# A transformer block on one core: the order of the work where a phase opens and where one ends

**Profile.** One profiled execution on the slowest core, in us unless ns is written; L12 is line 12 of the kernel. 1 busy time (PEld: TensorE's weight loads), 2 busy tenths in 40 slices (PEclk: granted clock), 3 DMA queues, 4 the chain that ended last, 5 costly groups with the idle time before them and its releaser, 6 DMA issues.

```text
span 1987.7 us, 32178 instructions
## 1 busy us (share of the span) xinstructions
PE 1784.8 (90%) x11513; PEld 1061.6 (53%) x11514; DVE 1316.7 (66%) x2934; ACT 827.5 (42%) x1140; POOL 980.9 (49%) x631
## 2 busy tenths in 40 slices
PE   5989989989987299995699999999999999999998
PEld 2333434334333299995455656556565465554654
DVE  5767787887876377775765666657656477565760
ACT  2645555655644044442153251442524424244242
POOL 1134354354255244444357385473863737737464
PEclk7889988988988699998799999999999999999999
DMA  6547536537542555554100100101001010010100
GB/s 113 91 128 138 87 111 139 92 108 136 86 159 95 228 207 211 215 213 134 41 2 1 44 1 11 33 1 43 1 12 33 2 43 1 9 35 1 33 1 11
DMA packets 81440, 151.52 MB, mean 76 GB/s; under 512 B 11638, under 2 KB 55318, under 8 KB 75420
## 3 DMA queue, kind: packets, MB, share of 16 engines
q1 hardware_dynamic: 77980, 141.12, 27.2%
q0 software_dynamic: 3072, 8.39, 1.3%
q10 hardware_dynamic: 256, 0.26, 0.1%
HBM read 84.47 MB, written 39.85 MB: 63 GB/s over the span
## 4 chain that ended last, share of the span: by engine, by line
PE 42%; POOL 4%; DVE 3%; issue 1%; ACT 1%; DMA 0%; POOLq 0%; DVEq 0%; SPq 0%
PE a_psO L729 12%; PE a_psS L715 11%; PE a_psO L752 6%; PE a_psM L689 5%; PE a_psS L677 4%; PE a_psS L742 3%; POOL a_k_tok L362 2%; POOL a_q_tok L362 2%; PE a_psS L661 2%; ACT a_probs L480 1%; DVE a_junk L546 1%; POOL a_oT L385 1%; DVE a_alibi L623 0%; DVE a_qL L536 0%; DVE a_turned L554 0%
## 5 line engine op out<-in xcount | busy, mean ns | idle before, releaser
L397 POOL TENSOR_TENSOR a_probs<-a_probs 128x1024 f32<-128x1024 f32 x144 | 341.8, 2402 | 300.1 <-PE a_psO L729 300.1
L546 DVE CUSTOM_DVE_ANT_0 a_junk<-a_psM,a_alibi 128x512 bf16<-128x512 f32 x512 | 333.3, 689 | 198.9 <-PE a_psM L689 195.6
L1330 DVE TENSOR_REDUCE f_n_tok<-f_psR 128x1 f32<-128x512 f32 x512 | 324.9, 682 | 99.6 <-PE f_psR L1563 97.3
L480 ACT ACTIVATE a_probs<-a_psS 128x1024 f32<-128x1024 f32 x256 | 248.9, 1024 | 271.4 <-PE a_psS L715 270.7
L1274 ACT ACTIVATE f_probs<-f_psS 128x1024 f32<-128x1024 f32 x256 | 247.9, 1023 | 189.1 <-PE f_psS L1582 187.6
L729 PE MATMUL a_psO<-a_probs,a_v 128*32 128x512 f32 x2048 | 244.0, 597 | 0.0
L1563 PE MATMUL f_psR<-f_kP,f_qP 48*128 48x512 f32 x512 | 163.6, 538 | 48.6 <-DVE f_n_tok L1330 34.1
L1563 PEld LDWEIGHTS f_psR<-f_kP,f_qP 48*128 48x128 f32 x512 | 65.1, 201 | 231.1 <-issue 105.9
L1595 PE MATMUL f_psO<-f_probs,f_v 128*32 128x512 f32 x1024 | 150.6, 663 | 0.3 <-ACT f_probs L1274 0.3
L689 PE MATMUL a_psM<-a_kH,a_qH 64*128 64x512 f32 x512 | 122.6, 474 | 29.0 <-DVE a_n_tok L546 28.8
L1142 POOL TENSOR_TENSOR f_oT<-f_oT,f_rsum 128x512 f32<-128x512 f32 x31 | 39.7, 1281 | 201.9 <-DVE f_rsum L1343 201.9
(11 more groups left out here) (212 smaller groups left out, 3547.4 us busy)
## 6 DMA issues: line engine op xcount, KB each, us to landing
w_w_high<-w_parts SPq DMA_DIRECT2D x23, 1024.0 KB, 5.4
w_w_low<-w_parts SPq DMA_DIRECT2D x23, 1024.0 KB, 7.5
sorted_rows<-f_zeros SPq DMA_DIRECT2D x6, 1408.0 KB, 5.6
f_kP<-f_high SPq DMA_DIRECT2D x64, 128.0 KB, 5.6
f_qP<-f_high SPq DMA_DIRECT2D x64, 128.0 KB, 7.3
f_w_raw<-in_L_ffn_W SPq DMA_DIRECT2D x16, 512.0 KB, 5.4
w_parts<-f_w_high SPq DMA_DIRECT2D x16, 512.0 KB, 2.7
w_parts<-f_w_low SPq DMA_DIRECT2D x16, 512.0 KB, 4.3
```

What stands on the lines that cost most here:

```text
L397: nc.gpsimd.tensor_tensor(slots, slots, probs[:, first - GRP:first - GRP + 2, :], ALU.add).then_inc(added.sem, 1)
L480: nc.scalar.activation(probs[:, slots, :], psS[:, 2 * p:2 * p + 2, :], ACT.Exp).then_inc(exp_done.sem, 1)
L546: nc.vector.tensor_tensor_reduce(out=junk[:, a, :], in0=psM[:, a, :], in1=alibi[:, h, :], scale=1.0, scalar=-3.0e38, op0=ALU.add, op1=ALU.max,
L1330: nc.vector.tensor_reduce(n_tok[:, c, column:column + 1], psR[:, ring_bank("max", batch, u), :], AX.X, ALU.max, negate=True).then_inc(max_ ...
```

**Starting point.**

| | before |
|---|---|
| median of 3 runs | 1988.62 us (1988.22 to 1990.94) |
| the profiled execution's own time | 1989.43 us |
| its span | 1987.7 us |
| mean granted clock of TensorE | 0.941 |
| busy: TensorE (PE) | 1784.8 us, 90% |
| VectorE (DVE) | 1316.7 us, 66% |
| GpSimd (POOL) | 980.9 us, 49% |
| ScalarE (ACT) | 827.5 us, 42% |
| plain attention, routing, experts, rotary attention | about 0 to 662, 662 to 680, 680 to 927, 930 to 1988 us |

**Reference program.**

```python
x = L0_attn_x                                    # 8 x 512 x 256
xn = _layernorm(x, axis=-1)
x = x + attn_ref(xn, Wq, Wk, Wv, Wo) + ffn_ref(xn, ...)

def attn_ref(x, Wq, Wk, Wv, Wo):                 # 16 heads of 64, 4 key heads
    q, k = q * cos + rotate_half(q) * sin, k * cos + rotate_half(k) * sin
    attn = einsum('bhqd,bhkd->bhqk', q, k) / sqrt(64) + slopes * rel
    return (softmax(attn) @ v) @ Wo

def ffn_ref(src, ...):                           # 16 heads of 16
    attn = softmax(q @ k * scale) @ v @ Wo + bo
    x = layer_norm(src + attn, ln1_g, ln1_b)
    keys = (x @ router_w + router_b)[..., 0]
    expert_idx = remainder(floor(keys), 4)
    y = relu(x @ W1[e] + b1[e]) @ W2[e] + b2[e]  # e is the row's expert
    return layer_norm(x + y, ln2_g, ln2_b)
```

**Change tried.** In the normalizations of the plain attention the addition of epsilon to the variances moves from VectorE to GpSimd, right ahead of the power (`raise_aggregate` in place of `aggregate_rows` and `raise_variance`). In the tables of extras the turned maxima stand behind the projection or the output of their period. In the last batch GpSimd does three scatters and the bias rows ahead of the first normalization and the power ahead of the other five scatters; VectorE does the dots and the second search for experts in other periods, and TensorE counts the seventh batch's rows in period (3, 2) instead of (3, 0). The next batch's x is normalized three rows and one row at a time instead of two and two. The slots of the first two tiles of the experts are read one phase earlier.

At the opening of the rotary attention Wk and Wv are loaded and split first, x's parts come ahead of Wq's, the 16 slope rows are made in three places (four, four, and eight between rotations), GpSimd clears two buffers only once the normalized x is there, and TensorE waits only for the identity. In the preparation of a rotary batch one maximum and four output products change places.

```diff
...
     PREPARE = [("proj", n) for n in range(8)] + [("k", 0), ("proj", 8), ("k", 1), ("proj", 9), ("q", 0), ("proj", 10),
-                                                 ("q", 1), ("max", 0), ("proj", 11), ("out", 4), ("max", 1),
+                                                 ("q", 1), ("max", 0), ("proj", 11), ("max", 1), ("out", 4),
                                                  ("max", 2), ("q", 2), ("out", 4), ("max", 3), ("out", 4),
...
         w_low = ctx.enter_context(nc.semaphore("a_w_low"))
-        STAGED, LOADS, WO_LOADS = 6 * 16, 4 * 16, 2 * GRP * 16
+        STAGED, KV_LOADS, WO_LOADS = 5 * 16, 2 * 16, 2 * GRP * 16
         x_in = sig("x_in", 1, step=16)
...
             sp.dma_start(xn[:, :, :], rows[0]).then_inc(x_in.sem, 16)
-            sp.dma_start(idn[:, :], ident).then_inc(staged, 16)
+            sp.dma_start(idn[:, :], ident).then_inc(idn_in, 16)
+            sp.dma_start(wkv[:, :, 0:KV * HD], Wk.rearrange("(c p) n -> p c n", p=P)).then_inc(kv_in, 16)
+            sp.dma_start(wkv[:, :, KV * HD:], Wv.rearrange("(c p) n -> p c n", p=P)).then_inc(kv_in, 16)
             sp.dma_start(positions, key_rows[1].partition_broadcast(P)).then_inc(staged, 16)
...
                 sp.dma_start(const_rows[HD * a:HD * a + 3, :], key_rows).then_inc(staged, 16)
-            sp.dma_start(wkv[:, :, 0:KV * HD], Wk.rearrange("(c p) n -> p c n", p=P)).then_inc(loads, 16)
-            sp.dma_start(wkv[:, :, KV * HD:], Wv.rearrange("(c p) n -> p c n", p=P)).then_inc(loads, 16)
+            sp.dma_start(wq[:, :, :], Wq.rearrange("(c p) n -> p c n", p=P)).then_inc(q_in, 16)
             sp.dma_start(rope_t[:, :, :, :].rearrange("p k t n -> p (k t) n"),
-                         rope.rearrange("k (t p) n -> p (k t) n", p=P)).then_inc(loads, 16)
-            sp.dma_start(wq[:, :, :], Wq.rearrange("(c p) n -> p c n", p=P)).then_inc(loads, 16)
+                         rope.rearrange("k (t p) n -> p (k t) n", p=P)).then_inc(rope_in, 16)
             heads = Wo.rearrange("(q e a d) n -> e a d q n", e=GRP, a=2, d=HALF)
...
             norm.raise_aggregate(pool, 0)
+            pool.wait_ge(xn_done.sem, xn_done.at(0, TT - 1))
             nc.gpsimd.memset(n_tok[:, :, :], 0.0).then_inc(cleared, 1)
...
             o_taken.grant(act)
-            act.wait_ge(staged, STAGED)
-            act.wait_ge(cleared, 3)
-            for a in range(2):
-                row = slice(HD * a, HD * a + 3)
-                nc.scalar.copy(kN[row, :], const_rows[row, :]).then_inc(rows_made, 1)
...
-            act.wait_ge(loads, LOADS)
-            for high, whole in ((wkvH, wkv), (wqH, wq)):
-                nc.scalar.copy(high[:, :, :], whole).then_inc(w_high, 1)
+            act.wait_ge(kv_in, KV_LOADS)
+            nc.scalar.copy(wkvH[:, :, :], wkv).then_inc(w_high, 1)
             for c in range(KC):
...
                 nc.scalar.copy(xH[:, c, :], psS[:, c, :]).then_inc(xH_done.sem, 1)
+            act.wait_ge(q_in, 16)
+            nc.scalar.copy(wqH[:, :, :], wq).then_inc(w_high, 1)
+            act.wait_ge(staged, STAGED)
+            act.wait_ge(cleared, 3)
+            for a in range(2):
+                row = slice(HD * a, HD * a + 3)
+                nc.scalar.copy(kN[row, :], const_rows[row, :]).then_inc(rows_made, 1)
             prepare(0)
...
+            def slope_rows(heads):
+
+                for h in heads:
+                    nc.vector.tensor_scalar(alibi[:, h, :], positions, slope_cols[:, h:h + 1], None,
+                                            ALU.mult).then_inc(alibi_made, 1)
+
             def prepare(b, before=None):
...
                 for kind, n in PREPARE:
+                    if before is None and (kind, n) == ("max", 0):
+                        dve.wait_ge(alibi_made, H)
+                        dve.wait_ge(slopes_set, 2 * TT)
                     if kind == "proj":
                         rotate(b, n)
+                        if before is None and n < NB - TT:
+                            slope_rows([NB - TT + n])
                     elif kind in "kq":
...
             norm.apply(dve, 0, xn, xn, xn_done)
+            dve.wait_ge(kv_in, KV_LOADS)
+            dve.wait_ge(w_high, 1)
+            nc.vector.tensor_tensor(wkvL[:, :, :], wkv, wkvH[:, :, :], ALU.subtract).then_inc(w_low, 1)
             dve.wait_ge(staged, STAGED)
-            for h in range(H):
-                nc.vector.tensor_scalar(alibi[:, h, :], positions, slope_cols[:, h:h + 1], None,
-                                        ALU.mult).then_inc(alibi_made, 1)
-            dve.wait_ge(alibi_made, H)
-            dve.wait_ge(slopes_set, 2 * TT)
-            dve.wait_ge(loads, LOADS)
-            for i, (low, whole, high) in enumerate(((wkvL, wkv, wkvH), (wqL, wq, wqH))):
-                dve.wait_ge(w_high, i + 1)
-                nc.vector.tensor_tensor(low[:, :, :], whole, high[:, :, :], ALU.subtract).then_inc(w_low, 1)
+            slope_rows(range(4))
             for c in range(KC):
...
                 nc.vector.tensor_tensor(xL[:, c, :], psS[:, c, :], xH[:, c, :], ALU.subtract).then_inc(xL_done.sem, 1)
+            slope_rows(range(4, NB - TT))
+            dve.wait_ge(q_in, 16)
+            dve.wait_ge(w_high, 2)
+            nc.vector.tensor_tensor(wqL[:, :, :], wq, wqH[:, :, :], ALU.subtract).then_inc(w_low, 1)
+            dve.wait_ge(rope_in, 16)
             prepare(0)
...
             sums_ps.grant(pe)
-            pe.wait_ge(staged, STAGED)
-            pe.wait_ge(ones_made, 1)
-            pe.wait_ge(rows_made, 2)
+            pe.wait_ge(idn_in, 16)
             reader = {"proj": rot_half, "v": v_done, "k": kL_done, "q": qL_done, "n": qN_done, "x": xL_done,
...
                 t, i, w = rotated(n)
+                if b == 0 and n % TT == 0 and n < 2 * TT:
+                    pe.wait_ge(w_low, n // TT + 1)
                 high, low = (wkvH, wkvL) if i is None else (wqH, wqL)
...
                 transpose(0, "x", c, c)
-            pe.wait_ge(w_low, 2)
             prepare(0)
+            pe.wait_ge(ones_made, 1)
+            pe.wait_ge(rows_made, 2)
             pe.wait_ge(wo_in, WO_LOADS)
...
     HALVES = (slice(0, FB), slice(FB, P))
-    EXTRAS = {(0, 1): [("maxima", 1), ("v", 1)], (1, 0): [("proj", 0)], (1, 1): [("maxima", 2), ("proj", 1)],
-              (1, 2): [("proj", 2)], (1, 3): [("proj", 3)], (2, 0): [("out", 0)], (2, 1): [("maxima", 3), ("out", 1)],
+    EXTRAS = {(0, 1): [("v", 1), ("maxima", 1)], (1, 0): [("proj", 0)], (1, 1): [("proj", 1), ("maxima", 2)],
+              (1, 2): [("proj", 2)], (1, 3): [("proj", 3)], (2, 0): [("out", 0)], (2, 1): [("out", 1), ("maxima", 3)],
               (2, 3): [("out", 2)], (3, 0): [("out", 3)], (3, 1): [("maxima", 0)], (3, 3): [("v", 0)]}
-    LAST_EXTRAS = {(0, 1): [("maxima", 1), ("v", 1)], (1, 0): [("out", 0)], (1, 1): [("maxima", 2), ("out", 1)],
+    LAST_EXTRAS = {(0, 1): [("v", 1), ("maxima", 1)], (1, 0): [("out", 0)], (1, 1): [("out", 1), ("maxima", 2)],
                    (1, 2): [("out", 2), ("counts", 0)], (1, 3): [("out", 3)], (2, 1): [("maxima", 3)],
-                   (3, 0): [("counts", 1)]}
+                   (3, 2): [("counts", 1)]}
     TURNED = {(0, 3): [("rows", 0, 0), ("rows", 1, 2)]}
...
-                norm1.raise_variance(pool, b)
+                norm1.raise_aggregate(pool, b)
                 pool.wait_ge(norm1.rstd_done.sem, norm1.rstd_done.at(b, 0))
...
                 if more:
-                    norm0.raise_variance(pool, b + 1)
+                    norm0.raise_aggregate(pool, b + 1)
                 if before:
...
                     low_part(b + 1, 1)
+                if not more:
+                    scatter_rows(0, 0, 3)
+                    add_bias_to_rows(b)
                 normalize(b, 0)
...
                 else:
-                    scatter_rows(0, 0, 8)
-                    norm1.raise_variance(pool, b - 1)
-                    add_bias_to_rows(b)
+                    norm1.raise_aggregate(pool, b - 1)
+                    scatter_rows(0, 3, 8)
                 normalize(b, 1)
...
                 elif at == (0, 3):
-                    norm0.apply(dve, b + 1, xn, xn, xn_done, rows=(2, 3))
+                    norm0.apply(dve, b + 1, xn, xn, xn_done, rows=(3,))
                 elif at == (1, 0) and before:
...
                 elif at == (0, 1):
-                    norm0.aggregate_rows(dve, b + 1)
+                    norm0.aggregate(dve, b + 1)
                 elif at == (0, 2):
-                    norm0.apply(dve, b + 1, xn, xn, xn_done, rows=(0, 1))
+                    norm0.apply(dve, b + 1, xn, xn, xn_done, rows=(0, 1, 2))
                 elif at == (1, 0) and before:
...
                     turn_sums(b - 1, QUADS - 1)
+                elif at == (0, 2):
+                    weigh_rows(b - 2, (0, 1))
                 elif at in ((1, 3), (2, 1), (3, 1)):
...
                     invert_sums(b - 1, QUADS - 1)
-                elif at == (0, 3):
-                    weigh_rows(b - 2)
```

(16 more changed lines are left out.)

**After the run.** Run time went down by 1.6%.

| | before | after |
|---|---|---|
| median | 1988.42 us (1981.38 to 1990.94, 4 runs) | 1952.69 us (1949.57 to 1956.04, 4 runs) |
| ratio | | 0.9839 (95%: 0.9821 to 0.9858) |
| profiled execution, its span | 1989.43, 1987.7 us | 1956.04, 1954.2 us |
| mean granted clock of TensorE | 0.941 | 0.953 |
| first exponentials of the last plain batch | 569.22 | 547.10 |

The last five rows are starts in the two timelines, and their differences tell where the 33.5 us between the two spans came from: 22.1 us were gained before the last plain batch began, 5.0 us were lost again in that batch and the places behind it, 2.1 us came from there to the end of the experts, 6.7 us from the opening of the rotary attention, and 7.6 us from its batches. These shares are of one execution of each kernel, and hold only roughly for the medians.

What follows compares the result with a forecast made beforehand. TensorE is busy for 90% of the span, so only stretches where it stands can save: 6 (last batch) + 1 (slots) + 6 (opening) + 1.5 (steady batches) = 14.5 us, giving 1974 us, 8 times in 10 between 1967 and 1981.

Steps and rivals of the forecast that it cites:

- a term of 1.5 us: Steady plain batches: VectorE loses two 0.17 us additions a batch, TensorE fills a few waits with a projection; 1.5 us in all.
- The strongest way to a slower kernel: Plain batches: maxima behind a projection reach scores late by DMA; 24 waits of 1 us give 1998 us; slower: 0.02.
- The last batch: Last plain batch: pause before the second count goes, about 9 us with the low clock; 6 us counted as arriving.
- The pause of 8.25 us before the second count: Last plain batch: TensorE's stand while VectorE awaits GpSimd's power 4.99 us, then scales for 5.01 us; should go.
- the end of GpSimd's scatters: Last plain batch: scatters end at 655.4, the phase's last power follows; their end moves only about 4 to 5 us.
- The opening: Rotary attention's opening: projections start about 9 us earlier, part returns between the rotations; 6 us remain.
- 9 were forecast: Rotary opening: clearing, four slope rows and short Wk and Wv split rearranged, so projections start about 9 us earlier.
- 3 were forecast: Rotary opening: eight slope rows at 0.4 us return between rotations and the clearing meets other VectorE work.
- The swap of a maximum with four output products: Listed under steady batches: swapping a maximum with four output products only trades their order; 0 us.
- The slots read earlier: Before the experts' phase: slots read earlier may give 1 us more.

**Why the prediction was wrong.**

The prediction was 1974 us, with 1967 to 1981 as its range; the kernel takes 1952.69 us instead of 1988.42 (ratio 0.9839). Faster was right, and 14.5 us were less than half of it.

**The main cause was a term of 1.5 us that is worth some 18 by the runs and 22 by the profiles.** The prediction took the additions of epsilon at 0.17 us each and called the steady batches nearly untouched. In six batches the addition took 1.78 us, because it stood until a bias addition of GpSimd was over (ends at 408.23 and 408.20 us), and TensorE, whose maxima waited behind it, then ran for ten microseconds at a granted clock of 0.51. The last quad of a batch, four of its 16 periods, took 21.1 us, and takes 15.4 us now. The profiles show 22.1 us gained before the last plain batch began; the execution of the kernel before that was profiled, at 1989.43 us, was near the slow end of its range, which began at 1971.84 us. With the additions alone moved, the kernel took 1966.68 us beside 1983.99 for the kernel before (0.9908), at the full clock in those quads. With the additions left on VectorE and GpSimd's power put ahead of its bias addition, so that the two no longer met there, it took 1966.41 us (0.9918). So the meeting of the two additions cost the time, not VectorE's work. In the trace of before it could be seen: these additions took 170 ns at least, 172 ns in the median and 1784 ns at most.

The Trainium skill, in the page "SBUF — State Buffer", section "Who interferes with whom", says that a VectorE instruction of the tensor_scalar kind can take the ports that it shares with GpSimd, and that whoever comes first keeps them for the whole instruction while the other stands still. The addition is such an instruction, and its end 0.03 us behind GpSimd's agrees.

**The gain was larger in that quad than over the batch.** Of 5.7 us a batch kept 3.2: GpSimd, with nearly the same work in a shorter batch, became late with the power of the next batch, VectorE waited 1.76 us, and TensorE's eight transposes took 1.94 us instead of 1.06. The kernel with the additions alone moved shows it too (a wait of 1.45 us; the two periods around it took 12.1 us, against 9.4 before and 12.6 after), so most of it is no effect of the other parts. Where the additions stayed on VectorE and only the meeting was avoided, the two periods took 11.1 us, so the moved addition is not the only reason either.

**The strongest way to a slower kernel did not come.** The fear was that the maxima, turned behind a projection, would reach the scores late. The scores' waits came to 4.4 us in the whole phase, against 6.0; alone, this order timed 5 us faster (0.9973), with no single place in its trace to show for it.

**The last batch: 6 us faster was forecast, and 5.0 us were lost; the step that failed was what reaches the end.** The pause of 8.25 us before the second count did go, and the four scalings fell from 5.01 to 1.66 us. But from the first exponentials to the last places the batch took 104.7 us instead of 99.7. The prediction took the end of GpSimd's scatters for the only limit. Two things stand in the traces in its place.

First, the steady batches' gain has a price here. With the additions alone moved, and the last batch as before, it took 103.2 us, and with the meeting avoided by GpSimd's order 103.6 us; in the first of these TensorE stood 6.25 us for a normalization ahead of its first output products, while GpSimd itself had waited 6.55 us for a load of weights; in the kernel before, TensorE came later relative to that load and stood 3.43 us at this place. So 3.5 of the 5.0 us lost came with the additions alone.

Second, the forecast gain came and was lost again at the end. The last output products started 74.0 us after the first exponentials in the kernel before and 68.3 us with the last batch's part alone; they started after 78.1 us with the additions alone moved and 73.3 us with the whole change. So this part brought 5.6 us up to there, and 4.8 us together with the order of the maxima in the faster kernel. But TensorE had waited just before these products (3.75 us with the part alone; 1.71 and 1.63 us with the whole change), and from their start to VectorE's first addition of their rows it took 15.69 and 12.59 us, at granted clocks of 0.83 and 0.86, where the two kernels with the old last batch took 7.25 and 7.56 us at 1.00. That the pauses made the clock fall fits, but was not tested, and the recorded products end 3.7 us before the addition in the kernel after, so part of this stretch stays unexplained. The part alone timed 1974.46 us (0.9952), of which its stretch explains 0.7 us; what it is worth was not settled.

**The opening: 6 us were forecast and 6.7 came.** The normalization beside GpSimd's clearing fell from 3.43 to 1.38 us and the projections start 7.8 us earlier after the load of x, where 9 were forecast; 1.1 us are lost from there to the first exponentials, where eight slope rows now stand between the rotations and 3 were forecast. Both terms were too large, by some 1 and 2 us, and their errors partly cancelled, so the near hit of the sum owes something to luck. Alone the part timed 0.9945, some 11 us, more than the 6.7 us that its stretch shows.

**The swap of a maximum with four output products: 0 was forecast.** It "only trades their order" missed that the products take 1.89 us, longer than the 0.80 us for which TensorE then waits in their place, and that they fit into the wait before the next maximum, in which TensorE had stood 1.59 us. Alone it timed 0.9957 (some 9 us). By the traces a rotary batch takes 0.4 us less, and batches of some 127.6 us, of which each of the six profiled kernels with the old order has one or two, don't occur in the two with the new one. With the whole change the rotary batches gained 7.6 us, of which the forecast had none.

**The slots read earlier: 1 us was forecast.** From the last places to the load of x behind the experts 2.1 us were gained; no run separates it, but the seven kernels that read the slots late took 259.8 to 261.6 us there, and the one that reads them early 258.8 us.

By the two profiles the forecast of 14.5 us missed 19.0: 20.6 us too little in the steady plain batches, 7.6 in the rotary batches, 1.1 and 0.7 at the experts and the opening, and 11.0 us too much in the last plain batch. So the miss would have been larger still if the last batch had kept what was forecast.

**What to carry to other kernels.**

Look at the longest instance of each small instruction, not at its mean: one that takes ten times its usual time and ends with an instruction of another engine is probably blocked by it, and moving either one a little is a cheap test and, here, was the cure. Price such a block by what TensorE does in the quad behind it, since the same 1.5 us cost nothing that shows where it had a projection to run, and up to 5.7 us a batch where it went down to the lower clock. After a gain, ask which engine with unchanged work is now the late one: here GpSimd's lateness gave back up to two of every five microseconds. And count a removed pause as gained only up to the next point where an engine waits: in the last batch 5 us were there, and were lost at the next wait.

**What the runs showed of the hardware.**

An addition on 4 elements a partition takes 0.17 us alone and 1.78 us when it starts 0.6 us into a GpSimd addition of 2.37 us; with GpSimd's work shifted the same instruction took 1.48 us, to the end of a GpSimd addition again (410.34 and 410.32 us). Longer instructions stretch too: VectorE's normalization of four tiles of 128x256 took 3.43 us beside GpSimd's clearing and 1.38 us without it.

The kernel before spreads over 18 us in 20 runs. The profiles suggest why: in the five profiled kernels in which VectorE's addition still meets GpSimd's, period (3, 1) took 6.2 to 6.7 us in each of the six batches, against 4.4 and 4.6 us in the three without this meeting, but the two periods behind it took from 6.7 to 12.0 us, against 6.7 to 6.8, by how long the lower clock lasted. That the meeting alone makes the spread is not shown: the four runs of the kernel with the additions moved lie within 3.0 us, but the five of the other kernel without the meeting lie within 8.9 us.
